# Softmax sums ahead of the other work in odd steps, one mask over two banks, and router counts carried by VectorE, in a two-layer attention and feed-forward kernel

## What was changed

In odd steps VectorE does the sums and the inverse before every part of the feed-forward and before the routing. In the first layer the two masks (one per score bank, with an inverse between them) become one instruction over both banks, with the inverse behind it. On TensorE, slot 2 of the feed-forward stands behind the output matmuls. VectorE keeps running counts of the router's choices block by block, and one matmul adds them where there were several.

```diff
@@ ranks (TensorE)
-                if u > 0:
-                    pe.wait_ge(MS["counted"], u)
-                    nc.tensor.matmul(dst, ones_pp[:, :], counts[:, u - 1, :]..., start=False, stop=False, ...)
-                for b in range(nb - 1):
-                    ins = nc.tensor.matmul(pf[1][:, (b + 1) * E:nb * E], ones_pp[:, :], chosen[:, b, :]..., ...)
+                pe.wait_ge(MS["counted"], u + 1)
+                b0 = 0 if u > 0 else 1
+                ins = nc.tensor.matmul(pf[1][:, b0 * E:nb * E], ones_pp[:, :], placed[:, u, b0:nb, :], start=False,
+                                       stop=True, skip_group_check=True)
@@ step (TensorE)
                 turn_probs(n, s, first)
+                if s % 2 == 0:
+                    output(s, G, prev, lay, first)
                 if f["s"] == 2:
                     slot(**f)
-                if s % 2 == 0:
-                    output(s, G, prev, lay, first)
@@ step (VectorE)
-            def masked_scores(n, s):
-
-                dve.wait_ge(SS["scores_ready"], n + 1)
-                wait_pos(dve, SS["probs_ready"], n - 3)
-                nc.vector.tensor_tensor(scores[s % 4][:, :, :], bank_of(s % 2),
-                                        causal[:, :].rearrange("p (a s) -> p a s", a=1).broadcast_to([P, HB, S]),
-                                        ALU.add).then_inc(SS["masked"], 1)
+            def masked_pair(n, s):
+
+                dve.wait_ge(SS["scores_ready"], n + 2)
+                wait_pos(dve, SS["probs_ready"], n - 2)
+                nc.vector.tensor_tensor(
+                    scores_all[:, s % 4:s % 4 + 2, :, :].rearrange("p t h k -> p (t h) k"), pair_bank(),
+                    causal[:, :].rearrange("p (a s) -> p a s", a=1).broadcast_to([P, 2 * HB, S]),
+                    ALU.add).then_inc(SS["masked"], 2)
...
                     if lay == 0:
-                        masked_scores(n, s)
+                        masked_pair(n, s)
                         if has_sums:
                             invert_sums(n, p4, before)
-                        masked_scores(n + 1, s + 1)
...
-                part(0)
-
                 if has_sums and s % 2 == 1:
                     exp_sums(n, p4, before)
+                if has_sums and (s % 2 == 1 or s >= STEPS):
+                    invert_sums(n, p4, before)
+                part(0)
                 part(1)
                 for u, t in routes(n):
                     route(u, t)
                 if n == LIST_AT:
                     early_list()
-                if has_sums and (s % 2 == 1 or s >= STEPS):
-                    invert_sums(n, p4, before)
                 part(2)
@@ choose (VectorE)
-                if u > 0:
-                    chain.link(nc.vector.tensor_reduce(tiles_e[:, :], by_e, AX_X, ALU.add))
-                    dve.wait_ge(MS["counted"], u)
-                    nc.vector.tensor_tensor(counts[:, u, :], counts[:, u - 1, :], tiles_e[:, :], ALU.add)...
+                for b in range(nb):
+                    dst = placed[:, u, b + 1, :] if b + 1 < nb else placed[:, u + 1, 0, :]
+                    if u == 0 and b == 0:
+                        ins = nc.vector.tensor_copy(dst, chosen[:, b, :])
+                    else:
+                        ins = nc.vector.tensor_tensor(dst, placed[:, u, b, :], chosen[:, b, :], ALU.add)
```

More of the change, by code:

```diff
@@ L178, in build_program @@
         chosen = sbuf("chosen", [P, QUAD, E])
-        counts = sbuf("counts", [P, len(UNITS), E])
+        placed = sbuf("placed", [P, len(UNITS) + 1, QUAD, E])
         rank = sbuf("rank", [P, QUAD, E])
@@ L743, in ranks @@
                 pe.wait_ge(MS["chosen"], u + 1)
-                dst = pf[1][:, 0:nb * E]
-                nc.tensor.matmul(dst, tri[:, :], chosen[:, 0:nb, :], start=True, stop=False, skip_group_check=True)
-                if u > 0:
-                    pe.wait_ge(MS["counted"], u)
-                    nc.tensor.matmul(dst, ones_pp[:, :], counts[:, u - 1, :].rearrange("p (a e) -> p a e", a=1)
-                                     .broadcast_to([P, nb, E]), start=False, stop=False, skip_group_check=True)
-                for b in range(nb - 1):
[L751 to L754, removed]
+                nc.tensor.matmul(pf[1][:, 0:nb * E], tri[:, :], chosen[:, 0:nb, :], start=True, stop=False,
+                                 skip_group_check=True)
+                pe.wait_ge(MS["counted"], u + 1)
+                b0 = 0 if u > 0 else 1
+                ins = nc.tensor.matmul(pf[1][:, b0 * E:nb * E], ones_pp[:, :], placed[:, u, b0:nb, :], start=False,
+                                       stop=True, skip_group_check=True)
                 if with_totals:
-                    pe.wait_ge(MS["counted"], u + 1)
-                    ins = nc.tensor.matmul(pf[1][:, QUAD * E:(QUAD + 1) * E], ones_pp[:, :], counts[:, u, :],
+                    ins = nc.tensor.matmul(pf[1][:, QUAD * E:(QUAD + 1) * E], ones_pp[:, :], placed[:, u + 1, 0, :],
                                            start=True, stop=True, skip_group_check=True)
@@ L1337, in slot @@
                         q_divide(q_scale[1], blocks(q_xn, NH), hv)
-            def bank_of(par):
-                return ps_scores[par][:, :].rearrange("p (h s) -> p h s", h=HB)
-            def masked_scores(n, s):
-                dve.wait_ge(SS["scores_ready"], n + 1)
-                wait_pos(dve, SS["probs_ready"], n - 3)
-                nc.vector.tensor_tensor(scores[s % 4][:, :, :], bank_of(s % 2),
-                                        causal[:, :].rearrange("p (a s) -> p a s", a=1).broadcast_to([P, HB, S]),
-                                        ALU.add).then_inc(SS["masked"], 1)
+            def masked_pair(n, s):
[5 more added lines that the diff above has]
+                    ALU.add).then_inc(SS["masked"], 2)
             def row_max(s):
@@ L1510, in choose @@
                 dve.wait_ge(MS["chosen"], u + 1)
-                by_e = chosen[:, 0:nb, :].rearrange("p b e -> p e b")
-                if u > 0:
-                    chain.link(nc.vector.tensor_reduce(tiles_e[:, :], by_e, AX_X, ALU.add))
-                    dve.wait_ge(MS["counted"], u)
[L1515 to L1518, removed]
+                wait_pos(dve, MS["counted"], u)
+                for b in range(nb):
[4 more added lines that the diff above has]
+                        ins = nc.vector.tensor_tensor(dst, placed[:, u, b, :], chosen[:, b, :], ALU.add)
+                    if b + 1 < nb:
+                        chain.link(ins)
+                ins.then_inc(MS["counted"], 1)
             def place(u):
```

## The program it belongs to

```python
x = x + L0_xattn(ctx, layernorm(x), ctx)          # 16 heads of 64, causal softmax over 128 keys
x = x + L0_ffn(layernorm(x))                      # fp4-quantised gate, up and down, silu
x = x + L1_xattn(layernorm(x), ctx)               # two softmaxes: 77 text keys, 51 image keys, summed
x = x + L1_ffn(layernorm(x))                      # 8 experts, top 2 of the router's logits
# x: (16, 128, 128) float32; ctx: (16, 128, 128) float32
```

## Where the time went without the edit

| what | before |
|---|---|
| time, median of 3 (lowest, highest) | 657.88 us (657.78, 658.57) |
| profiled execution: its own time, its span | 660.63 us, 658.9 us |
| TensorE matmul busy | 600.9 us, 91% |
| VectorE busy | 492.3 us, 75% |
| ScalarE busy | 463.0 us, 70% |
| GpSimd busy | 306.8 us, 47% |
| matmul busy in 150 to 240 us / 400 to 470 us / 600 to 658 us | 85.49 of 90 / 68.00 of 70 / 39.17 of 58 us |

### One profiled run, no edit

How to read it: one execution, slowest core, us unless ns; L and a number is a source line. 1 busy time by engine, 2 the same in 40 slices (tenths; PEclk the granted TensorE clock), 3 DMA queues, 4 the chain that set the end, 5 groups by cost and what they waited for, 6 DMA issues and landing times.

```text
span 658.9 us, 16401 instructions
## 1 busy us (share of the span) xinstructions
PE 600.9 (91%) x5665; PEld 555.5 (84%) x5665; DVE 492.3 (75%) x1255; ACT 463.0 (70%) x1347; POOL 306.8 (47%) x444
## 2 busy tenths in 40 slices
PE   5898999999999999999989999999998989979980
PEld 5787889888888889999979989898887978969980
DVE  6588987797887978889898896876675655655644
ACT  4987999888888886666666765677656364646762
POOL 4375354444434443454445443435275574456550
PEclk9999999999999999999999999999999696989995
DMA  9800000000000000336753020000000032222215
GB/s 224 264 1 1 1 2 1 2 2 1 1 2 1 2 17 10 121 83 141 139 119 67 1 81 2 1 2 2 1 26 22 27 107 55 57 61 58 69 49 196
DMA packets 49626, 33.33 MB, mean 51 GB/s; under 512 B 9524, under 2 KB 46104, under 8 KB 49544
## 3 DMA queue, kind: packets, MB, share of 16 engines
q1 hardware_dynamic: 47272, 27.61, 16.8%
q0 software_dynamic: 2272, 4.67, 2.1%
HBM read 17.64 MB, written 14.63 MB: 49 GB/s over the span
## 4 chain that ended last, share of the span: by engine, by line
PE 54%; DVE 14%; ACT 11%; issue 11%; POOL 5%; DMA 2%; another core or an unknown queue 1%; SPq 0%; POOLq 0%; DVEq 0%; ACTq 0%
PE ps_j L646 6%; PE ph L1826 6%; PE ps_t L799 5%; PE py L1837 5%; PE ps_h L833 5%; PE ps_s L861 5%; PE ps_h L815 5%; ACT scores L1082 4%; PE ps_j L404 4%; POOL probs L1640 3%; PE ps_j L406 3%; PE ps_j L405 3%; PE pf L733 2%; PE pf L676 2%; DVE scores L1346 2%
## 5 line engine op out<-in xcount | busy, mean ns | idle before, releaser
L1640 POOL TENSOR_TENSOR probs<-scores,rsums 128x308 f32<-128x308 f32 (+1 forms) x192 | 151.1, 802 | 196.0 <-DVE rsums L1382 195.7
L1045 ACT ACTIVATE probsT<-ps_t 128x512 f32<-128x512 f32 x128 | 76.2, 595 | 54.4 <-PE ps_t L799 53.8
L1082 ACT ACTIVATE scores<-scores,neg_max 128x128 f32<-128x128 f32 x256 | 91.6, 397 | 5.8 <-DVE neg_max L1352 5.8
L799 PE MATMUL ps_t<-ident,probs 128*128 128x128 f32 x512 | 78.2, 275 | 8.9 <-POOL probs L1640 8.8
L1374 DVE TENSOR_REDUCE sums<-scores 128x4 f32<-128x308 f32 (+2 forms) x156 | 66.2, 458 | 26.2 <-ACT scores L1086 24.4
L815 PE MATMUL ps_h<-probsT,V 128*64 128x128 f32 x1024 | 71.0, 281 | 5.4 <-ACT probsT L1045 2.5
L799 PEld LDWEIGHTS ps_t<-ident,probs 128*128 128x128 f32 x512 | 59.0, 141 | 13.0 <-POOL probs L1640 11.7
L833 PE MATMUL ps_h<-Wo,headsT 128*128 128x128 f32 x512 | 69.1, 278 | 0.8 <-ACT headsT L1038 0.7
L815 PEld LDWEIGHTS ps_h<-probsT,V 128*64 128x64 f32 x1024 | 55.4, 138 | 14.1 <-ACT probsT L1045 5.0
L833 PEld LDWEIGHTS ps_h<-Wo,headsT 128*128 128x128 f32 x512 | 63.0, 194 | 1.8 <-ACT headsT L1038 1.8
L861 PE MATMUL ps_s<-KT,QT 64*128 64x128 f32 x800 | 59.0, 288 | 0.8 <-ACT KT L927 0.8
(11 more groups left out here) (248 smaller groups left out, 1640.4 us busy)
## 6 DMA issues: line engine op xcount, KB each, us to landing
xs_scratch<-xs SPq DMA_DIRECT2D x8, 1032.0 KB, 7.5
xt<-xs_scratch SPq DMA_DIRECT2D x39, 64.5 KB
w1b<-in_L_ffn_w_dram SPq DMA_DIRECT2D x1, 2048.0 KB, 9.3
big_raw<-in_L_ffn_w_dram SPq DMA_DIRECT2D x8, 256.0 KB
ysum<-y_scratch SPq DMA_DIRECT2D x4, 512.0 KB, 6.0
Wo<-in_L_xattn_Wo_dram SPq DMA_DIRECT2D x2, 512.0 KB, 4.5
out_dram<-x_sb SPq DMA_DIRECT2D x4, 256.0 KB, 2.4
x_sb<-in_x_dram SPq DMA_DIRECT2D x3, 256.0 KB, 9.3
```

The source lines that it names most:

```text
L799: ins = nc.tensor.transpose(ps_pT[:, j * S:(j + 1) * S], probs[s % 2][:, j, :], ident[:, :])
L1045: nc.scalar.activation(probsT[(s - 2) % 4][:, :, :].rearrange("p h s -> p (h s)"), ps_pT[:, :], ACT.Copy).then_inc(SS["pT_copied"], 1)
L1082: ins = nc.scalar.activation(scores[s % 4][:, j, :], scores[s % 4][:, j, :], ACT.Exp, bias=neg_max[:, 0, s % 4, j:j + 1], **total)
L1640: ins = nc.gpsimd.tensor_tensor(probs[(s - 1) % 2][:, :, k0:k1], scores[r][:, :, k0:k1], rsums[:, r, i, :].rearrange("p (h a) -> p h a", a ...
```

## Measured

Slower: a run takes 0.95% more time than it did.

The change made the kernel slower: 663.59 us median of 13 runs (661.06 to 667.01) against 657.88 us (653.44 to 660.20) before, a ratio of 1.0095 with a 95% interval of 1.0067 to 1.0123. That is about 6 us, and lies outside the range that was given.

The account below looks back on a forecast made before the run. TensorE was taken to bound both attention layers, with time coming back only where it waits. 5.3 us back, less 1.8 us lost and some 0.7 us to new waits, gave 2.8 us: 655.1 us, range 652.3 to 658.3.

Parts of the forecast that it names:

- TensorE's waits at the next even step's transposes: Both attention layers: waits for GpSimd's division go, about 2 us back in the first layer and 3.3 us in the second.
- new waits: Attention layers: a part of the time won back turns into other waits, some 0.7 us lost.
- the strongest way to the other side: Odd steps: late centring delays GpSimd; with later mask inverse, 1.5 us lost each, about 660 us; chance of slower 0.16.
- One mask over both score banks: First layer: even step's inverse starts about 0.6 us later behind the wide mask, some three times; about 1.8 us lost.
- The feed-forward swap: Feed-forward slot 2 behind the output matmuls: does nothing, so its 2.1 us of waits stay.
- The router's counts: Router: a few tiny matmuls leave TensorE, two short VectorE operations come per four-block unit; under 0.5 us either way.

## Review

### Why the prediction was wrong

The forecast was 655.1 us, 0.4% faster; the kernel became about 6 us slower.

- **What removed waits was right, what they were worth was not.** It said that an odd step's inverse, moved ahead of the quantiser, would end TensorE's waits at the next even step's transposes, and bring back 5.3 us. Those waits did vanish: about 2.0 us in the first layer and 3.3 us in the second. But VectorE is nearly full in these layers (74.3 of 90 us from 150 to 240 us before the change) and works in order, so everything that now stood behind the inverse was late instead: in the second layer the wait of the value matmuls for the low part of the normalised rows rose from 1.2 to 4.9 us, and in the first layer their wait for the copied probabilities rose from 2.0 to 3.4 us. The step that failed is to count a removed wait as time, with a term of only 0.7 us for new waits, and without following the work that was pushed back.

- **The main cause: sums and inverse first in odd steps, 9.7 us up to step 118.** Step 118 is one of the last of the 128 attention steps; the stretch from step 4 to it took 455.41 us before the change. With the order of the odd steps alone put back, and the mask and the counts kept, this stretch fell from 465.59 to 455.85 us, and the whole kernel took 655.7 us, as long as before the change (ratio 1.000, 0.996 to 1.004). About 1.4 of the 9.7 us is TensorE's clock, which fell at one place of the changed kernel. The sums ahead cost nothing by themselves: with the centring put ahead of them and the inverse put back behind the quantiser, and the sums still ahead of all else, the stretch took 455.62 us. Two mechanisms make up the loss.

- **The larger one was missed: the early inverse starts GpSimd's division in front of VectorE's quantiser.** The quantiser's multiply over 128x256 that took 284 ns on average took 988 ns in the changed kernel, where all eight started during a division; in one step the multiply and the addition behind it took 1.05 and 1.68 us instead of 0.28 and 0.43. With the inverse alone put back behind these operations the multiply was short again (294 ns), the stretch became 7.0 us shorter (4.1 us where the centring was already put back), and the kernel took 659.6 us instead of 663.6 us. Four quantiser operations, the 128x256 multiply and addition and the two small scalings, were busy 9.6 us in the kernel before and 19.9 us after (2.3, 4.4, 1.4 and 1.5 us; then 7.9, 5.3, 3.7 and 3.0 us); a multiply over 128x704 got back 1.2 us of that (5.4 to 4.2 us). The Trainium skill, page "SBUF — State Buffer", section "Who interferes with whom", says that VectorE and GpSimd share a pair of ports under an exclusive lock, that VectorE's scalar operations in their two-port modes and its operations with two SBUF inputs need it, and that whichever was issued first blocks the other for its whole instruction. The traces agree: the slow multiply, started 0.14 us into a 1.04 us division, ended 0.15 us behind it, and with the order turned round the division took 1.19 us.

- **The second was named, as the strongest way to the other side, and left out of the sum.** That sentence said that centring behind the sums delays GpSimd's normalisation and its next division, 1.5 us for each such step, and ends at 660 us. It did: in the step looked at, the normalisation began 1.1 us later against the score matmuls, ScalarE and VectorE each stood still 1.81 us (0.71 and 1.00 us before), and the next division came 1.6 us later; three pairs of steps in which this happens (from 42, 52 and 62 on) became 1.6, 1.6 and 1.1 us longer, so the 1.5 us was about right. With the centring alone put ahead of the sums, each of the three pairs was 1.1 us shorter again and 5.9 us of the stretch came back (2.9 us where the inverse was already put back); in the whole time it was 2.9 us. It should have been in the sum: the chain of semaphores from the centring through ScalarE and GpSimd back to VectorE was in the code that was moved.

- **One mask over both score banks: right mechanism, too large a term.** It was put at 1.8 us lost, for the inverse that starts 0.6 us later. The delay is there (0.5 us), and it costs 0.85 us up to step 118 with the old odd order. With the new order nothing is seen: two masks put back alone made the stretch 1.0 us shorter, but 1.4 us of that is the clock in two steps without a mask. By whole times, adding the wide mask to the carried counts cost 2.7 us (652.97 to 655.71 us); why that is more than the stretch shows wasn't found.

- **The feed-forward swap moved nothing**, as forecast, since slot 2 of the feed-forward falls on odd steps only, and the output matmuls stand in even ones.

- **The router's counts: put at under 0.5 us either way, 4.7 us faster when measured, for a reason that stays open.** With the counts alone changed the kernel took 652.97 us, a ratio of 0.9928. Seen directly are 2.8 us on TensorE: 20 of the 44 rank matmuls went, and their width says little of their time (two with 8 columns took 0.37 us, two with 32 columns 0.39 us, both at the full clock), so calling them tiny undersized the term. But at the same granted clock of 0.979 or more the kernel before took 653.3 us (8 of 31 executions) and the one with the counts alone 652.9 us (all 10): by whole times most of the gain goes with a higher clock. Whether the counts are what kept it up isn't shown. Counts and clock together hid part of the odd order's cost: 10.2 us lost in the layers, 4.5 us back behind them.

### What to carry to other kernels

An instruction that is moved forward also moves all that now stands behind it: follow each displaced instruction to the engines that wait for it before counting the gain. And ask what a result sets off: an inverse that comes sooner starts another engine's work sooner, and if that engine and this one get in each other's way, the best place for it is behind the operations that would collide. A change of several parts is to be judged part by part; here the counts alone ran 4.7 us faster and stood in one change with an order that lost more. Before such a gain is put down to instructions that went, compare executions at the same granted clock: here that left 0.4 us.

### What the runs showed of the hardware that was not expected

- An fp32 scalar operation and a two-input operation of VectorE took three to four times as long in one step where they started during a GpSimd instruction (0.28 to 1.05 us, 0.43 to 1.68 us). Two reductions over 128x512 did not: together they took 1.27 us in the kernel before, where they started at 164.94 us, 0.42 us into a division, and 1.28 us in the changed kernel, where they started 0.13 us ahead of one.
- In the changed kernel TensorE's granted clock dropped to 0.59 on average in 397 to 401 us, so it ran for most of them at the lower of its two levels, behind a stretch in which it had waited 1.84 us for VectorE at once. The windows (columns: from and to us, length, busy us of TensorE, its weight load, VectorE, ScalarE and GpSimd with their instructions, granted clock, DMA share, GB/s):

```profile
392.00:397.00 5.00, 3.06 (x39) 2.53 (x39) 4.93 (x12) 2.67 (x6) 1.36 (x3) 1.00 0.00 0
397.00:401.00 4.00, 4.00 (x25) 3.83 (x22) 3.96 (x10) 1.86 (x4) 2.38 (x4) 0.59 0.02 4
```

  These two steps took 12.2 us, where they took 9.7 us before. With two masks put back the same wait was there, the clock stayed at 1.00, and the two steps lost 1.2 us instead of 2.5; so about 1.4 us of the 10.2 us is the clock's, and the wait alone doesn't decide whether it falls.
